# A row's last maximum moved into the running-maximum scan: two candidates a row

## The edit

The third halving is taken away. TensorE transposes the two candidates of each row (four tiles instead of two) and writes them to alternate columns of the tile that the scan reads, which is 256 long instead of 128 for each half of the channels. The penalty row gets a zero between every two entries, so the table of row facts grows from 2 x 128 to 3 x 128 numbers a block, and its load for each block with it. The scan's result is read back at every second column. The bank that the scan reads is now filled by the candidates alone, and the transposes back go to another bank.

```diff
@@ build @@
-        m.row_table = nc.dram_tensor("row_table", (BLOCKS, 2 * 128), F32, kind="Internal").ap()
+        m.row_table = nc.dram_tensor("row_table", (BLOCKS, 3 * 128), F32, kind="Internal").ap()
...
-            m.peak = [chunk_sb(f"run_peak{u}", [128, 2, 129]) for u in range(RING)]
+            m.peak = [chunk_sb(f"run_peak{u}", [128, 2, 257]) for u in range(RING)]
@@ make_rows @@
-        row_facts = sb("row_facts", [BLOCKS, 2, 128])
+        row_facts = sb("row_facts", [BLOCKS, 3 * 128])
+        penalties, row_ends = row_facts[:, 0:256].rearrange("p (r k) -> p r k", k=2), row_facts[:, 256:384]
...
+                chain(v.memset(row_facts[:, 0:256], 0.0))
...
-                chain(v.tensor_scalar(row_facts[:, 0, :], m.keep[:, 0:128], -1.0, -LOWEST, ALU.add, ALU.mult))
+                chain(v.tensor_scalar(penalties[:, :, 0], m.keep[:, 0:128], -1.0, -LOWEST, ALU.add, ALU.mult))
@@ attention @@
-        row_peak = ring("row_peak", [128, CHANNELS])
...
-        peak_t_ps = m.psum[3][:, 0:256].rearrange("p (k r) -> p k r", k=2)
-        back_ps = m.psum[3][:, 256:512]
+        peak_t_ps = m.psum[3].rearrange("p (h r k) -> p h r k", h=2, k=2)
+        back_ps = m.psum[7][:, 256:512]
@@ attention, TensorE @@
                         pe.wait_ge(row_peaked, n + 1)
-                        at_least(pe, run_taken, n)
                         for h in range(2):
-                            last = t.transpose(peak_t_ps[:, h, :], row_peak[u][:, h * 128:(h + 1) * 128], m.ident[:, :])
+                            for k in range(2):
+                                last = t.transpose(peak_t_ps[:, h, :, k], higher[:, 4 + k, h * 8:(h + 1) * 8, :].rearrange("p i o -> p (i o)"), m.ident[:, :])
                         last.then_inc(peak_turned, 1)
...
                         pe.wait_ge(peak_run, 2 * n + 2)
+                        at_least(pe, run_taken, n)
                         for h in range(2):
-                            last = t.transpose(back_ps[:, h * 128:(h + 1) * 128], m.peak[u][:, h, 1:129], m.ident[:, :])
+                            last = t.transpose(back_ps[:, h * 128:(h + 1) * 128], m.peak[u][:, h, 2:257:2], m.ident[:, :])
@@ attention, VectorE @@
-                        at_least(dve, peak_turned, n - 2)
...
-                        dve.wait_ge(halved, 2 * n + 1)
-                        v.tensor_tensor(higher[:, 4:6, :, :], higher[:, 0:2, :, :], higher[:, 2:4, :, :], ALU.max).then_inc(halved, 1)
-                        dve.wait_ge(halved, 2 * n + 2)
-                        v.tensor_tensor(row_peak[u][:, :].rearrange("p (i o) -> p i o", o=FEATS), higher[:, 4, :, :], higher[:, 5, :, :], ALU.max).then_inc(row_peaked, 1)
+                        dve.wait_ge(halved, n + 1)
+                        at_least(dve, peak_turned, n)
+                        v.tensor_tensor(higher[:, 4:6, :, :], higher[:, 0:2, :, :], higher[:, 2:4, :, :], ALU.max).then_inc(row_peaked, 1)
...
                         for h in range(2):
-                            v.tensor_tensor_scan(m.peak[u][:, h, 1:129], row_facts[u][:, 0, :], peak_t_ps[:, h, :],
-                                                 before[:, h, 128:129], ALU.add, ALU.max).then_inc(peak_run, 1)
+                            v.tensor_tensor_scan(m.peak[u][:, h, 1:257], row_facts[u][:, 0:256], peak_t_ps[:, h, :, :].rearrange("p r k -> p (r k)"),
+                                                 before[:, h, 256:257], ALU.add, ALU.max).then_inc(peak_run, 1)
```

More of the change, by code:

```diff
@@ L351, in _ @@
                 for part in in_two(BLOCKS):
-                    sp.dma_start(m.row_table[part, :], row_facts[part, :, :].rearrange("p k r -> p (k r)")).then_inc(restart_out, 16)
+                    sp.dma_start(m.row_table[part, :], row_facts[part, :]).then_inc(restart_out, 16)
                 sp.wait_ge(restart_out, 32)
@@ L387, in _ @@
                     chain(nc.gpsimd.memset(m.coded[t][:, :, PIECES * FEATS:], 1.0))
-                chain(nc.gpsimd.memset(m.peak[RING - 1][:, :, 128:129], LOWEST))
+                chain(nc.gpsimd.memset(m.peak[RING - 1][:, :, 256:257], LOWEST))
                 chain(nc.gpsimd.iota(id_i[:, :], pattern=[[1, 1]], base=0, channel_multiplier=1))
@@ L478, in _ @@
                 nc.tensor.transpose(length_ps, length[:, :], m.ident[0:BLOCKS, 0:BLOCKS]).then_inc(rows_turned, 1)
-                nc.tensor.transpose(own_end_ps, row_facts[:, 1, :], m.ident[0:BLOCKS, 0:BLOCKS]).then_inc(rows_turned, 1)
+                nc.tensor.transpose(own_end_ps, row_ends, m.ident[0:BLOCKS, 0:BLOCKS]).then_inc(rows_turned, 1)
             @block.vector
@@ L588, in _ @@
                 chain(v.scalar_tensor_tensor(m.keep[:, 0:128], begin[:, :], float(EDGES), m.keep[:, 0:128], ALU.is_lt, ALU.mult))
-                chain(v.tensor_scalar(row_facts[:, 0, :], m.keep[:, 0:128], -1.0, -LOWEST, ALU.add, ALU.mult))
+                chain(v.tensor_scalar(penalties[:, :, 0], m.keep[:, 0:128], -1.0, -LOWEST, ALU.add, ALU.mult))
                 chain(v.tensor_tensor(upto[:, :], m.keep[:, 1:129], column_no[0:BLOCKS, :], ALU.mult))
                 chain(v.tensor_tensor(upto[:, :], column_no[0:BLOCKS, :], upto[:, :], ALU.subtract))
-                chain(v.tensor_tensor_scan(row_facts[:, 1, ::-1], m.keep[:, 1:129][:, ::-1], upto[:, ::-1], 127.0, ALU.mult, ALU.add))
+                chain(v.tensor_tensor_scan(row_ends[:, ::-1], m.keep[:, 1:129][:, ::-1], upto[:, ::-1], 127.0, ALU.mult, ALU.add))
                 v.tensor_scalar(beyond[:, :], begin[:, 0:1], -1.0, float(EDGES), ALU.mult, ALU.add).then_inc(begins_ready, 1)
@@ L598, in _ @@
                 v.tensor_tensor(length[:, 127:128], begin_next[:, :], begin[:, 127:128], ALU.subtract).then_inc(rows_ready, 1)
-                chain(v.tensor_tensor(first_end[:, :], row_no[:, 0:1], row_facts[:, 1, 0:1], ALU.add))
+                chain(v.tensor_tensor(first_end[:, :], row_no[:, 0:1], row_ends[:, 0:1], ALU.add))
                 chain(v.tensor_copy(m.first_end[0:BLOCKS, :], first_end[:, :]))
@@ L627, in attention @@
         pair = ring("pair", [128, SLOTS, FEATS, 2, FEATS])
-        row_peak = ring("row_peak", [128, CHANNELS])
         higher = ctx.enter_context(nc.sbuf_tensor("higher", [128, 6, FEATS, FEATS], F32))
-        row_facts = ring("row_facts_at", [128, 2, 128])
+        row_facts = ring("row_facts_at", [128, 3 * 128])
         stored = ring("stored", [128, 2 * CHANNELS])
@@ L718, in step @@
                         at_least(sp, shifted, nn - 2)
-                        sp.dma_start(row_facts[un][:, :, :].rearrange("p k r -> p (k r)"),
+                        sp.dma_start(row_facts[un][:, :],
                                      m.row_table[bass.ds(nn, 1), :].rearrange("a w -> (a w)").partition_broadcast(128)).then_inc(facts_in[un], 16)
@@ L1033, in step @@
                         at_least(dve, summed, n - 2)
-                        v.tensor_tensor(same[u][:, :], row_facts[u][:, 1, :], m.own_end[:, bass.ds(n, 1)].broadcast_to([128, 128]), ALU.is_equal).then_inc(nodes_marked, 1)
-                        dve.wait_ge(halved, 2 * n + 1)
-                        v.tensor_tensor(higher[:, 4:6, :, :], higher[:, 0:2, :, :], higher[:, 2:4, :, :], ALU.max).then_inc(halved, 1)
-                        dve.wait_ge(halved, 2 * n + 2)
-                        v.tensor_tensor(row_peak[u][:, :].rearrange("p (i o) -> p i o", o=FEATS), higher[:, 4, :, :], higher[:, 5, :, :], ALU.max).then_inc(row_peaked, 1)
+                        v.tensor_tensor(same[u][:, :], row_facts[u][:, 256:384], m.own_end[:, bass.ds(n, 1)].broadcast_to([128, 128]), ALU.is_equal).then_inc(nodes_marked, 1)
+                        dve.wait_ge(halved, n + 1)
+                        at_least(dve, peak_turned, n)
+                        v.tensor_tensor(higher[:, 4:6, :, :], higher[:, 0:2, :, :], higher[:, 2:4, :, :], ALU.max).then_inc(row_peaked, 1)
                     if j is not None and u == 2 and is_chunk(q + LEAD):
```

## The computation

```python
w_m = (efeat @ W_msg + b_msg).reshape(E, in_f, -1)
w_a = (efeat @ W_attn + b_attn).reshape(E, in_f, -1)
h_src = feat[src][:, :, None]
e1 = w_m * h_src
e2 = w_a * h_src
seg_max = jax.ops.segment_max(e2, dst, num_segments=N)
ex = jnp.exp(e2 - seg_max[dst])
denom = jax.ops.segment_sum(ex, dst, num_segments=N)
attn = ex / denom[dst]
ft = jax.ops.segment_sum(e1 * attn, dst, num_segments=N)
return ft.sum(axis=1)
```

## Where the time went without the edit

| | |
|---|---|
| median of 3 runs | 2917.1 us (2914.09 to 2921.34) |
| the profiled execution: its time | 2920.56 us |
| its span in the trace | 2918.8 us |
| VectorE (DVE) busy | 2464.5 us, 84% |
| TensorE matmul (PE) busy | 2409.1 us, 83% |
| ScalarE (ACT) busy | 2065.9 us, 71% |
| GpSimd (POOL) busy | 1861.4 us, 64% |
| 300 to 1500 us (attention): DVE / ACT / PE / POOL busy | 1105.24 / 1007.39 / 991.36 / 831.96 us |
| granted TensorE clock there | 0.98 of full speed |

### Its profile

One profiled execution on the slowest core, in us unless ns is written; L12 is line 12 of the kernel. 1 busy time (PEld: TensorE's weight loads), 2 busy tenths in 40 slices (PEclk: granted clock), 3 DMA queues, 4 the chain that ended last, 5 costly groups with the idle time before them and its releaser, 6 DMA issues. The chain is left out here.

```text
span 2918.8 us, 39510 instructions
## 1 busy us (share of the span) xinstructions
PE 2409.1 (83%) x9246; PEld 1178.3 (40%) x9246; DVE 2464.5 (84%) x3377; ACT 2065.9 (71%) x5972; POOL 1861.4 (64%) x1772
## 2 busy tenths in 40 slices
PE   4488888888888878888888867999999479999991
PEld 3233433333333333334344444444444234444440
DVE  6589999988999989999999967888888558888884
ACT  3588888888888888888888744666666156666661
POOL 7777777777777777772111043777776267777743
PEclk7699999999999999999999966999999779999996
DMA  1233233333332333332222134444433033333320
GB/s 38 77 94 94 82 100 97 98 94 97 96 97 79 100 97 93 97 89 77 66 66 66 53 116 100 104 103 98 103 98 92 25 96 91 89 93 93 93 76 19
DMA packets 171077, 250.95 MB, mean 86 GB/s; under 512 B 48039, under 2 KB 119808, under 8 KB 170690
## 3 DMA queue, kind: packets, MB, share of 16 engines
q1 hardware_dynamic: 108376, 194.96, 20.3%
q0 software_dynamic: 62560, 54.61, 10.1%
HBM read 166.04 MB, written 83.27 MB: 85 GB/s over the span
## 5 line engine op out<-in xcount | busy, mean ns | idle before, releaser
L761 POOL DMA_INDIRECT record<-in_x,edge_in x757 | 876.8, 1158 | 230.7 <-issue 226.2
L1706 POOL DMA_INDIRECT got<-projected,message_at x720 | 695.4, 966 | 284.4 <-issue 218.5
L923 PE MATMUL banks<-pair,same_node 128*128 128x512 f32 x1722 | 818.7, 604 | 0.0
L828 ACT ACTIVATE pair<-banks,runs 128x32 f32<-128x32 f32 x3936 | 727.8, 336 | 70.5 <-PE banks L935 70.5
L1739 PE MATMUL banks<-hot,x_parts 128*128 128x512 bf16 x2808 | 660.4, 380 | 30.5 <-ACT hot L1773 28.8
L1011 DVE TENSOR_TENSOR pair<-banks,runs 128x1536 f32<-128x1536 f32 x246 | 430.4, 1749 | 5.9 <-PE banks L944 5.2
L1739 PEld LDWEIGHTS banks<-hot,x_parts 128*128 128x128 bf16 x2808 | 276.4, 102 | 382.1 <-issue 122.7
L923 PEld LDWEIGHTS banks<-pair,same_node 128*128 128x128 f32 x1722 | 324.0, 194 | 257.4 <-issue 247.1
L1769 ACT ACTIVATE distance<-layer_facts,minus_line 128x1024 bf16<-128x1024 f16 x312 | 341.0, 1140 | 27.2 <-DMA layer_facts<-fact_table 24.0
L1839 DVE SCALAR_TENSOR_TENSOR typed<-layer_facts,group_no,banks 128x512 f32<-128x512 uint8 x312 | 233.2, 747 | 137.0 <-PE banks L1747 129.4
L776 POOL DMA_INDIRECT runs<-records,facts x123 | 139.9, 1137 | 297.7 <-DVE pair L1011 268.0
(11 more groups left out here) (349 smaller groups left out, 2953.4 us busy)
## 6 DMA issues: line engine op xcount, KB each, us to landing
layer_facts<-fact_table SPq DMA_DIRECT2D x156, 512.0 KB, 3.7
row_sums<-stored SPq DMA_DIRECT2D x123, 256.0 KB, 2.0
records<-record SPq DMA_DIRECT2D x32, 816.0 KB, 4.6
row_facts_at<-row_table SPq DMA_DIRECT2D x123, 128.0 KB, 3.0
row_peaks<-run_rows SPq DMA_DIRECT2D x123, 128.0 KB, 2.8
record<-in_x,edge_in POOLq DMA_INDIRECT x806, 2.4
got<-projected,message_at POOLq DMA_INDIRECT x720, 2.5
edge_in<-in_edges SPq DMA_DIRECT2D x32, 216.0 KB, 4.2
```

Source lines behind the costliest of these rows:

```text
L761: pool.indirect_dma_start(m.record[t][:, c, X_AT:X_AT + FEATS], None, d.x, bass.IndirectOffsetOnAxis(m.edge_in[t][:, c, FEATS:FEATS + 1], ...
L828: last = a.activation(pair[u1][:, s, f, :, :].rearrange("p c o -> p (c o)"), made[:, (f - low) * 2 * FEATS:(f - low + 1) * 2 * FEATS], ACT ...
L923: last = t.matmul(sums_ps[:, :], same_first[v][:, :] if s == 0 else same[v][:, :], pair[v][:, s, :, :, :].rearrange("p i c o -> p (i c o)" ...
L1706: pool.indirect_dma_start(got[i][:, s, :], None, m.projected[k], bass.IndirectOffsetOnAxis(m.message_at[:, n, s:s + 1], 0)).then_inc(got_i ...
```

## A guess before measuring

Two nearly level paths, VectorE's own work and TensorE's sums then transposes, were taken to meet at the scan. Halfway between their costs, +0.55 us a block, 68 us over 123 blocks, gave 2985 us, 8 in 10 between 2935 and 3035 us.

## Timing with the edit

The edit cost 2.2% of the run time.

| | before | after |
|---|---|---|
| median of 4 runs each | 2918.98 us | 2982.89 us (2980.89 to 2985.5) |
| ratio to before, 95% interval | 1 | 1.0222 (1.0204 to 1.0239) |
| span of the profiled execution | 2918.8 us | 2981.4 us |
| VectorE (DVE) busy, whole span | 2464.5 us | 2476.1 us |
| TensorE matmul (PE) busy, whole span | 2409.1 us | 2439.7 us |

The kernel became 64 us slower, 2.2%. All of it lies in the attention: the subtraction of the last block begins at 1675.36 us before and at 1739.03 us after, 63.7 us later, which accounts for the 62.6 us by which the span grew.

A forecast was written before the change was run, and what follows sets the result against it.

The forecast's parts named there:

- The maximum that was taken away: VectorE, attention: removes 425 ns a block; where VectorE waits for TensorE before the scan, this only lengthens the wait.
- The price of the scan: VectorE's two scans a block: 128 more steps each at about 2.0 ns, 0.26 us each, 0.52 us for both.
- The price of the transposes: TensorE directly before the scan: four tiles instead of two, so the scan begins 0.38 us later where VectorE waits.
- How the delay is handed on: After the scan: transposes back, held maximum and subtraction form a chain through three engines that passes the delay on.
- What held the other blocks: Blocks where VectorE comes last: the two more transposes hide behind its next multiplication, and the block grows by 0.1 us.
- halfway between 0.9 and 0.1 us: Attention blocks: between +0.9 us where VectorE waits for TensorE and +0.1 us where VectorE comes last; taken as +0.55 us.

## Afterwards

### Why the prediction came out right, and which of its steps did not

**The time and the direction held.** Forecast were 2985 us, with 2935 to 3035 us as the range; measured were 2982.9 us against 2919.0 us. The main cause is the scan, made twice as long on the chain that sets each block of the kernel after: with the scans alone cut back to 128 steps, all else of the change kept, the kernel took 2914.3 us, no different from before (ratio 0.9998, 0.9982 to 1.0014). That the size came out within 5 us is luck in part, as the last step below shows.

**The maximum that was taken away bought nothing: held.** The prediction said that where VectorE waits for TensorE, removing work from VectorE only lengthens the wait. With the maximum put back into the kernel after, the time was 2984.9 us; with the maximum alone taken out of the kernel before, it was 2916.6 against 2915.8 us. The wait ahead of the scan swallowed it: 1.46 us a block without the maximum, 1.02 us with it put back.

**The price of the scan: held.** The prediction put 128 more steps at 0.26 us; measured were 735 less 467 ns, 0.27 us, twice a block 0.54 us. The Trainium skill, DVE: opcode table, instruction layouts, handler registers and perf-mode slots, section 6, says that the built-in running scan goes at half throughput. The profile agrees: 268 ns over 128 more steps are 2.1 ns a step, and the elementwise maxima of the kernel before, 682 ns for 512 numbers and 1209 ns for 1024, take 1.03 ns a number. The rows of the kernel before, 700 to 1500 us, the last for the link below:

```profile
L1030 DVE TENSOR_TENSOR higher<-pair 128x1024 f32<-128x1024 f32 x63 | 76.2, 1209 | 0.0
...
L1036 DVE TENSOR_TENSOR higher<-higher 128x512 f32<-128x512 f32 x62 | 42.3, 682 | 0.0
...
L1062 DVE TENSOR_TENSOR pair<-pair,banks 128x2048 f32<-128x2048 f32 x63 | 143.4, 2277 | 3.1 <-PE banks L978 3.1
```

**The price of the transposes: mis-sized.** The prediction took two more for 0.38 us, as long as the first two. Four took 0.60 us, so the two more cost 0.22 us: four records of 273 ns each stand within the 0.60 us, so they overlap. With two transposes instead of four the kernel took 2963.5 us, 19 us less, and in blocks without gathers 0.22 us a block less. So a block on the chain grew by 0.54 + 0.22 us; measured in those blocks were 0.75 us, forecast 0.9.

**How the delay is handed on: wrong link.** The prediction let it run through the transposes back, the held maximum and the subtraction. Those have time to spare: the subtraction waited for TensorE 3.1 us in 63 blocks before and not at all after. The delay goes on in VectorE's own order (scan, two multiplications, subtraction) and then through ScalarE's exponentials and copy and TensorE's sums to the next transposes.

**What held the other blocks: the wrong step.** The prediction said that where VectorE did not wait for TensorE, it was VectorE's own row of work that came last, and went halfway between 0.9 and 0.1 us, with a little off because the wait for records gets shorter. It was mostly GpSimd: with half of its feature gathers left out the kernel before fell by 52 us, to 2864.5 us, and its VectorE no longer waited for records; the kernel after stayed within 5 us of its time, at 2978.5 us. GpSimd's gathers made a block last 12.95 us where the chain through the scan takes 12.52 us (the pace with half of the gathers), so 0.43 us of the longer chain was hidden. Further, the prediction had no term for TensorE's clock: after the change it fell in more blocks, and six of TensorE's sums by node were slow (over 3.5 us instead of 2.74) in 16 of 69 blocks, where they were in 6 of 75 in the run that gave the 12.52 us. On average they took 3.13 instead of 2.87 us, 0.26 us more; each block with slow sums was 1.7 us longer than one after the same stop with quick sums, 27 us of the kernel after in all. Together 0.75 + 0.26 - 0.43 = 0.58 us, where 0.59 us were measured. The forecast of 0.55 us thus met the size of this stretch by another sum, and by luck. It does not even follow from its own terms: halfway between 0.9 and 0.1 us is 0.50 us, and taking a little off leaves less.

**Open.** The wait of 2.0 us after which TensorE's clock fell occurs about as often before as after (24 of 73 and 23 of 69 waits for the turned features were over 1.8 us from 260 to 1200 us), yet slow sums followed it 7 times before and 16 times after. That TensorE also waits longer for the scan after the change (0.83 us a block where it waited 0.45 us) is a candidate that was only argued. So is the pace itself: after the change the slow sums come back with every third block, five times in a row from 411.74 to 576.71 us, and before never closer than nine blocks. Whether the transposes could stand ahead of the sums in TensorE's order, so that the maximum taken away would be worth something, was not tried.

### What to carry to other kernels

Before work is taken from the busiest engine, look at the next wait on that engine: if another engine ends it, the removal only lengthens the wait, and what is added behind the wait is paid in full. Split a loop's profile by what runs beside it: here the same change cost 0.75 us in blocks without gathers and 0.59 us in blocks with them, where GpSimd hid 0.43 us and TensorE's clock took 0.26 us more. Compare both prices before folding an elementwise operation into a scan: the maximum over 256 numbers took 425 ns, while the 2 x 128 scan steps that replaced it took 0.54 us, so that even on one engine alone it was a loss.

### What the runs showed of the hardware

- A scan of 256 steps took 735 ns, one of 128 steps 467 ns, and one of 128 that reads and writes every second column 468 ns: the stride of two cost nothing that shows.
- Four transposes of 128 x 128 in 32-bit floats issued in a row took 0.60 us, two took 0.38 us.
- With GpSimd as the pace setter (the kernel before), the gathers of the records were issued in 964 ns each and those of the features in 1163 ns; where VectorE's chain set the pace (the kernel after), in 1716 and 1027 ns, as GpSimd's groups of the kernel after show for 300 to 1100 us. So the mean of such an issue is not a constant of the kernel:

```profile
L762 POOL DMA_INDIRECT record<-in_x,edge_in x475 | 487.6, 1027 | 144.8 <-issue 143.9 <-ACT pair L829 0.9
L777 POOL DMA_INDIRECT runs<-records,facts x59 | 101.3, 1716 | 67.1 <-DVE pair L1013 40.5 <-issue 26.6
```

- TensorE's clock fell to a mean of 0.60 over a stretch of 4.3 us that followed a stop of 2.00 us, which cost the six sums of that block 1.7 us. Blocks with such slow sums took 15.17 us, blocks with a stop as long and quick sums 13.48 us.
